# Queries and keys of a 16-head attention split and written to DRAM earlier, their two parts stored once and one of them read twice

## The chip, the core and the metric

One core of a Trainium2 chip runs the kernel. The metric is the device time of one execution in microseconds, median of the runs shown; lower is better. Engines are named TensorE (PE, its weight loads PEld), VectorE (DVE), ScalarE (ACT), GpSimd (POOL) and the queue that issues DMAs (SP).

## What is computed

A tower of a language model over 4 batches of 512 tokens, width 256: two layers of one-head causal attention and MLP, then 16-head causal attention, a top-1 mixture of 8 experts, 16-head linear attention, and a top-2 mixture of 16 experts. The change touches the stage of 16-head attention and the last MLP step before it:

```python
def _L0_attn_ref(x, W_key, W_query, W_value, W_proj):
    ...
    def proj(W):
        return jnp.einsum('btc,oc->bto', x, W).reshape(b, t, h, hd).transpose(0, 2, 1, 3) * inv_sqrt_c
    k = proj(W_key)
    q = proj(W_query)
    v = proj(W_value)
    scores = jnp.einsum('bhqd,bhkd->bhqk', q, k) * hd ** (-0.5)
    scores = jnp.where(causal, scores, -jnp.inf)
    weight = jax.nn.softmax(scores, axis=-1)
    out = jnp.einsum('bhqk,bhkd->bhqd', weight, v)
    ...
h = _L0_tok_ref(...)
h = h + _L0_attn_ref(_layernorm(h, axis=-1), ...)
```

## The kernel before

**Steps.** `SEQ` lists 32 steps (u), a stage for one batch each. Steps 12 to 15 are the second layer's MLP, steps 16 to 19 (`HEADS_FIRST` = 16) the 16-head attention ("heads"), steps 20 to 23 top-1. Each engine runs its own written-out instruction stream, step after step; semaphores tie them. Inside a step an engine also does parts of the next ones: the normalisation (`norm_part` on VectorE with `root` on ScalarE), the turned input (keys T0, T1: transposes on TensorE into a PSUM bank, high part copied by ScalarE, low part subtracted by VectorE) and the projections q0, q1, k0, k1, v0, v1 (a key is one bank of 512 columns). All of these go through two PSUM banks, `ring`, in turn, in the order that `step_keys` and `ring_plan` write down; a key waits until the last user of its bank is drained.

**Precision.** A float32 value is kept as a high and a low part (fp32r), and a product is three matmuls: high by high, high by low, low by high. For scores, the 16 rows of a head's query are stacked as three places (high, low, high) and those of its key as (high, high, low), `STACK` = 48 rows, so that one matmul over 48 rows makes all three.

**The way of queries and keys.** ScalarE writes the high part and VectorE the low part of each key into `stacked` (lines 1414, 1777, 1779). `stack_out(u)` (line 633) waits for all four keys and writes them to the DRAM tensor `stacks` with 12 DMAs, 256 KB each: two sides, two halves, three places, 8 heads by 16 rows each. `group_read(t)` (line 644) reads quad t (4 heads; there are 16 quads, t = 4 (u - 16) + c) into one of four `groups` with 4 DMAs of 48 rows, 768 KB in all. A group's buffer is free when its quad's weights are done.

**A quad.** `fill(g, i)` (line 992) on TensorE does a piece of the weights of quad g // 12 and one of the scores of quad i // 12; a quad has `FILLS` = 12 of them. Scores run `LEAD` = 21 fills ahead: VectorE takes the least score of each row (`scores_least`, line 1895). When a quad's 12 score fills are through, key m (`least_turned`, in TensorE's fill 4 of the quad before) turns the leasts, ScalarE and VectorE split them (line 1904), and `least_out(t)` (line 657) sends them with 4 small DMAs into two more rows of the group, against two rows of ones. The weight matmul (50 rows) then has the least score subtracted, and ScalarE takes its exp (line 1468). The first weight fill of a quad waits for `least_out(t)` (`least_in`), its first score fill for the group (`group_in`). `weigh_heads` multiplies by the values; keys n, y, z scale and project the outputs.

**Order now.** The last MLP step (15) runs up0 to up7, z0, T0, T1, z1, then q0 to k1 and v0, v1 of step 16. In the heads stage `KEY_AT` (line 130) places q0, q1, k0, k1 of the next step in quad 0 after fills 0, 2, 8 and 10 and v0, v1 in quad 2; `TURN_AT` places T0, T1 of the step after it in quad 3. `FIRST_PARTS` (line 292) puts step 17's two norms among the 21 leading fills, `NORM_PARTS` those of the later ones. On SP the order is: wait for z1 of step 15, 8 small DMAs of ones, `stack_out(16)`, group reads 0 to 2, `least_out(0)`; then for each t the group read t + 3, `least_out(t + 1)`, and, in a batch's quad 0, `stack_out` of the next step behind it, and weight loads `load_chunk`.

```python
for t in range(B * QUADS):
    u, c = quad_of(t)
    if c != 1 and t + 3 < B * QUADS:
        group_read(t + 3)
    if t + 1 < B * QUADS:
        least_out(t + 1)
    if c == 0 and same_next(u):
        stack_out(u + 1)
    if c == 1 and t + 3 < B * QUADS:
        group_read(t + 3)
```

## Time and profile before

| | us |
|---|---|
| median of 3 runs | 1289.53 (1286.99 to 1289.85) |
| the profiled execution | 1289.73 |
| its span | 1287.9 |
| TensorE busy in it | 1015.6 (79%) |
| VectorE busy | 738.1 (57%) |
| ScalarE busy | 425.0 (33%) |
| GpSimd busy | 330.7 (26%) |
| mean granted TensorE clock | 0.851 of full speed |

The rows further down come from this one execution. Times in them are microseconds from the span's start. A timeline row is: start, length, engine, line of the kernel, operation, tile written <- tile read, shape, number of instructions merged; in square brackets the idle time of that engine just before, and what ended it. "issue" as a releaser means that the engine waited for nothing that the profile shows. "48*128 48x512" is a matmul of 48 rows by 128 columns of weights over 512 columns. The 16-head stage runs from about 466 to 800 us.

### The profile page before, as it was taken

To read this page: it belongs to the slowest core of one execution; us is meant where nothing else is said; L and a number is where in the kernel's file an instruction comes from. 1 tells how busy PE (TensorE), PEld (TensorE's weight loads), DVE (VectorE), ACT (ScalarE), POOL (GpSimd) and SP (SyncE) were. 2 spreads that over 40 slices of the span, in tenths; PEclk is the share of its full clock that TensorE was granted. 3 is DMA by queue.
4 is the path that set the end of the run, shared out by engine and by line. 5 is a ranking of instruction groups with operands and counts; after the bars stand their busy time and mean duration, and the time that the engine had idled before them with its cause. 6 is when DMAs were issued, how large, how long until landed. Compare 5 with 4: busy or idle time off the path is not lost.

```text
span 1287.9 us, 16260 instructions
## 1 busy us (share of the span) xinstructions
PE 1015.6 (79%) x5748; PEld 795.9 (62%) x5748; DVE 738.1 (57%) x2003; ACT 425.0 (33%) x814; POOL 330.7 (26%) x253
## 2 busy tenths in 40 slices
PE   6788888877788944759696998999987786299993
PEld 5666777766577832434353444777766665289993
DVE  3456666444666616746565660566374556389881
ACT  2223222223222211535454553111313332266661
POOL 6002322133334000122221113000000023668774
PEclk8889999989899985858788766798998886599997
DMA  9240000001000023252524301000000013368764
GB/s 231 84 165 1 1 1 1 1 19 32 1 2 7 1 100 74 73 151 50 164 51 130 70 2 34 1 1 1 1 1 17 17 50 103 97 158 203 186 129 96
DMA packets 55738, 80.69 MB, mean 63 GB/s; under 512 B 7627, under 2 KB 33613, under 8 KB 55377
## 3 DMA queue, kind: packets, MB, share of 16 engines
q1 hardware_dynamic: 47472, 70.11, 18.4%
q0 software_dynamic: 8192, 9.65, 4.8%
q8 instruction: 41, 0.67, 0.2%
q14 instruction: 33, 0.26, 0.1%
HBM read 51.53 MB, written 31.93 MB: 65 GB/s over the span
## 4 chain that ended last, share of the span: by engine, by line
PE 45%; DVE 12%; issue 5%; DMA 4%; SPq 4%; ACT 3%; POOL 1%; POOLq 0%; DVEq 0%; ACTq 0%
PE ring L893 24%; PE s_bank L893 9%; PE pt_bank L893 5%; PE o_bank L893 4%; SPq L641 3%; DVE s_bank L1895 2%; DMA stacks<-stacked 1%; PE pt_bank L1335 1%; DVE xT_hl L1769 1%; DVE stats L1688 1%; DMA group<-stacks 1%; DVE hid_hl L1966 1%; PE ring L920 1%; POOL summed L874 1%; PE ring L1061 1%
## 5 line engine op out<-in xcount | busy, mean ns | idle before, releaser
L893 PE MATMUL ring<-wide_hl,hid_hl 128*128 128x256 f32 x1344 | 182.1, 295 | 29.1 <-DVE hid_hl L1966 22.7
L893 PEld LDWEIGHTS ring<-wide_hl,hid_hl 128*128 128x128 f32 x1344 | 173.0, 200 | 37.1 <-DVE hid_hl L1966 26.8
L1895 DVE CUSTOM_DVE_ANT_0 s_bank<-s_bank,causal 128x512 f32<-128x512 f32 (+3 forms) x256 | 121.3, 511 | 125.3 <-PE s_bank L893 125.1
L893 PE MATMUL s_bank<-group 48*128 48x512 f32 (+7 forms) x384 | 108.3, 450 | 76.7 <-issue 28.6
L893 PEld LDWEIGHTS s_bank<-group 48*128 48x128 f32 (+1 forms) x384 | 56.9, 224 | 129.1 <-DVE least L1895 50.0
L831 POOL TENSOR_SCALAR_AFFINE_SELECT weights<-weights 128x512 f32<-128x512 f32 x64 | 40.9, 651 | 313.7 <-ACT weights L1468 313.7
L807 POOL TENSOR_TENSOR xn<-xn,rows 128x1024 f32<-128x1024 f32 x12 | 45.9, 3828 | 288.8 <-DVE xn L1706 288.8
L893 PE MATMUL ring<-xT_hl,wide_hl 128*128 128x512 f32 x384 | 95.4, 408 | 3.2 <-DVE xT_hl L1769 3.2
L893 PEld LDWEIGHTS ring<-xT_hl,wide_hl 128*128 128x128 f32 x384 | 74.5, 196 | 21.7 <-DVE xT_hl L1769 3.7
L893 PE MATMUL ring<-xT_hl,proj_hl 128*128 128x512 f32 x240 | 76.2, 472 | 13.5 <-DVE xT_hl L1769 13.2
L1397 ACT ACTIVATE xT_hl<-ring 128x512 fp32r<-128x512 f32 x64 | 36.6, 596 | 148.7 <-PE ring L920 148.7
L874 POOL DMA_INDIRECT summed<-probT,target x48 | 76.9, 1601 | 32.8 <-issue 11.6
L1468 ACT ACTIVATE weights<-s_bank 128x512 f32<-128x512 f32 (+1 forms) x96 | 50.3, 524 | 78.8 <-PE s_bank L893 77.2
L1769 DVE TENSOR_TENSOR xT_hl<-ring,xT_hl 128x512 fp32r<-128x512 f32 x64 | 42.5, 686 | 57.2 <-ACT xT_hl L1397 56.8
L1555 ACT ACTIVATE probT<-ring,up_b 128x512 f32<-128x512 f32 x64 | 43.9, 688 | 91.2 <-PE ring L893 84.6
L1468 ACT ACTIVATE weights<-pt_bank 128x512 f32<-128x512 f32 (+1 forms) x96 | 50.7, 528 | 63.6 <-PE pt_bank L893 63.6
L893 PEld LDWEIGHTS ring<-xT_hl,proj_hl 128*128 128x128 f32 x240 | 52.3, 227 | 30.3 <-DVE xT_hl L1769 14.8
L920 PE MATMUL ring<-ident,xn 128*128 128x128 f32 x256 | 42.2, 303 | 33.9 <-DVE xn L1757 13.6
L893 PE MATMUL ring<-proj_hl,xT_hl 128*128 128x256 f32 (+1 forms) x384 | 62.3, 315 | 1.2 <-DVE xT_hl L1769 1.1
L1389 ACT ACTIVATE sd<-mv,eps_c 128x4 f32<-128x4 f32 x32 | 9.5, 297 | 161.5 <-DVE mv L1691 161.5
L893 PE MATMUL pt_bank<-group 50*128 50x512 f32 (+3 forms) x128 | 52.3, 452 | 13.0 <-DVE least L1895 6.3
L893 PEld LDWEIGHTS ring<-proj_hl,xT_hl 128*128 128x128 f32 x384 | 55.3, 192 | 9.7 <-DVE q_hl L1785 2.5
(239 smaller groups left out, 1991.1 us busy)
## 6 DMA issues: line engine op xcount, KB each, us to landing
qk<-in_w_rows SPq DMA_DIRECT2D x32, 512.0 KB, 4.2
stacks<-stacked SPq DMA_DIRECT2D x48, 256.0 KB
group<-stacks SPq DMA_DIRECT2D x64, 192.0 KB, 4.5
slots_x<-kvm SPq DMA_DIRECT2D x20, 256.0 KB, 4.4
probT<-slots_x SPq DMA_DIRECT2D x16, 260.0 KB, 3.6
fold_raw<-in_fold_w SPq DMA_DIRECT2D x2, 1024.0 KB, 6.7
vodd<-in_L_tok_wup SPq DMA_DIRECT2D x4, 512.0 KB, 7.5
vodd<-in_L_tok_wdown SPq DMA_DIRECT2D x4, 512.0 KB, 3.9
```

What stands on the lines that cost most here:

```text
L641: sync.dma_start(stacks[u - HEADS_FIRST, side, 8 * c:8 * c + 8, HD * place_:HD * (place_ + 1), :], stacked[:, side, y, c, :].bitcast(F32)) ...
L807: step(pool.tensor_tensor(out=xn[:, p, :, :], in0=xn[:, p, :, :], in1=row(r), op=ALU.mult))
L831: pool.affine_select(out=cells, in_=cells, compare_op=ALU.is_ge, fill=0.0, base=0, pattern=[[0, 4], [1, P]], channel_multiplier=-1).then_i ...
L874: pool.indirect_dma_start(out=summed, out_offset=bass.IndirectOffsetOnAxis(ap=target[0:n, e, i:i + 1], axis=0), in_=rows_, in_offset=None, ...
L893: return pe.matmul(out, lhsT, rhs, start=start, stop=stop, **kw)
L920: ins = pe.transpose(bank[:, t * P:(t + 1) * P], xn[:, p, t, c * P:(c + 1) * P], ident[:, :])
L1061: ins = pe.transpose(bank[:, qt * P:(qt + 1) * P], sums[:, qt * P:(qt + 1) * P], ident[:, :])
L1397: act.activation(xT_hl[:, 0, p, int(k[1]), :], bank[:, :], ACT.Copy).then_inc(xT_hi, 1)
L1468: act.activation(cells, bank, ACT.Exp, scale=-1.0).then_inc(we_exped, 1)
L1555: act.activation(relu[:, m % 4, :], bank[:, :], ACT.Relu, bias=up_b[:, l, m:m + 1]).then_inc(ring_empty(key), 1)
L1769: dve.tensor_tensor(out=xT_hl[:, 1, p, c, :], in0=bank[:, :], in1=xT_hl[:, 0, p, c, :].bitcast(F32), op=ALU.subtract).then_inc(ring_empty( ...
L1895: ins = dve.tensor_tensor_reduce(out=cells, in0=cells, in1=causal[:, T - w:T], scale=1.0, scalar=3.0e38, op0=ALU.add, op1=ALU.min, accum_o ...
```

## The change

- `stacks` holds two parts (high, low) of 16 rows for each head in place of three places; `stack_out` writes 8 DMAs of 256 KB in place of 12.
- `group_read` reads, for each side and half, both parts as 32 rows and the high part once more as 16 rows: 8 DMAs in place of 4, with the same bytes. For the key side the 32 rows go to places two and three, for the query side to one and two.
- The last MLP step has T0 after up5, T1 after up6, and q0 to k1 of step 16 after up7, ahead of z0 and z1; v0, v1 stay behind z1. VectorE and ScalarE follow, and do step 17's norms in this step's tail.
- In the heads stage T0, T1, q0 to k1 of step 17 lie among the 21 leading fills (`LEAD_AT`), key m0 after fill 13 in place of 17. v0, v1 of the next step lie in quad 0; T0, T1, q0, q1 of the step after it in quad 2 and k0, k1 in quad 3. The norms lie in quads 0 and 1.
- On SP the rows of ones and `stack_out(16)` no longer wait for z1 of step 15 (only those of groups 2 and 3 wait). `stack_out(17)` follows `least_out(0)`, `stack_out(18)` and `(19)` follow `least_out(4)` and `least_out(8)`. Groups 1 and 2 exchange buffers.

```diff
@@ -127,9 +127,11 @@
 HEADS_FIRST = 4 * B
-KEY_AT = {(0, 0): "q0", (0, 2): "q1", (0, 8): "k0", (0, 10): "k1", (2, 8): "v0", (2, 10): "v1"}
+KEY_AT = {(0, 8): "v0", (0, 10): "v1"}
 LAST_AT = {(1, 1): "y0", (1, 2): "y1", (1, 8): "z0", (1, 10): "z1"}
-TURN_AT = {(3, 1): "T0", (3, 8): "T1"}
+AHEAD_AT = {(2, 1): "T0", (2, 3): "T1", (2, 8): "q0", (2, 10): "q1", (3, 0): "k0", (3, 2): "k1"}
+LEAD_AT = {2: "T0", 3: "T1", 6: "q0", 8: "q1", 10: "k0", 12: "k1"}
+LEAST_AT = 13
@@ -150,8 +152,8 @@
         out.append((u + 1, KEY_AT[c, f]))
-    if (c, f) in TURN_AT and same_next(u):
-        out.append((u + 2, TURN_AT[c, f]))
+    if (c, f) in AHEAD_AT and same_next(u) and (stage_of(u + 2) == "heads" or AHEAD_AT[c, f][0] == "T"):
+        out.append((u + 2, AHEAD_AT[c, f]))
     return out
...
@@ -287,9 +292,8 @@
-NORM_PARTS = {(0, 6): 0, (1, 1): 1, (1, 4): 2, (1, 6): 3, (2, 1): 4, (2, 6): 5}
-ROOTS = {(0, 8): 0, (2, 3): 1}
-FIRST_PARTS = {1: 0, 4: 1, 6: 2, 8: 3, 9: 4, 11: 5}
+NORM_PARTS = {(0, 1): 0, (0, 5): 1, (0, 9): 2, (1, 0): 3, (1, 4): 4, (1, 9): 5}
+ROOTS = {(0, 3): 0, (1, 6): 1}
...
@@ -439,7 +443,7 @@
         y_bank = s_bank[0:3] + pt_bank + [o_bank]
-        stacks = nc.dram_tensor("stacks", (B, 2, HEADS, STACK, T), F32, kind="Internal").ap()
+        stacks = nc.dram_tensor("stacks", (B, 2, HEADS, 2, HD, T), F32, kind="Internal").ap()
         slots_x = nc.dram_tensor("slots_x", (SLOTS, ROW), F32, kind="Internal").ap()
@@ -635,10 +639,10 @@
                         drained(sync, (u, f"{n}{c}"))
-                for side, parts in enumerate(((0, 1, 0), (0, 0, 1))):
+                for side in range(2):
                     for c in range(KD):
-                        for place_, y in enumerate(parts):
-                            sync.dma_start(stacks[u - HEADS_FIRST, side, 8 * c:8 * c + 8, HD * place_:HD * (place_ + 1), :],
+                        for y in range(2):
+                            sync.dma_start(stacks[u - HEADS_FIRST, side, 8 * c:8 * c + 8, y, :, :],
                                            stacked[:, side, y, c, :].bitcast(F32)).then_inc(stacked_out, 16)
@@ -647,11 +651,14 @@
                 if c == 0:
-                    sync.wait_ge(stacked_out, 16 * 12 * (u - HEADS_FIRST + 1))
+                    sync.wait_ge(stacked_out, 16 * 8 * (u - HEADS_FIRST + 1))
                 for side in range(2):
                     for hh in range(2):
-                        heads_ = stacks[u - HEADS_FIRST, side, 4 * c:4 * c + 4, :, :].rearrange("(i hh) r t -> hh r i t", hh=2)[hh]
-                        sync.dma_start(groups[t % GROUPS][64 * hh:64 * hh + STACK, side, :, :].bitcast(F32), heads_)\
+                        parts = stacks[u - HEADS_FIRST, side, 4 * c:4 * c + 4, :, :, :].rearrange("(i hh) y d t -> hh (y d) i t", hh=2)[hh]
+                        pair, single = 64 * hh + HD * side, 64 * hh + 2 * HD * (1 - side)
+                        sync.dma_start(groups[t % GROUPS][pair:pair + 2 * HD, side, :, :].bitcast(F32), parts)\
+                            .then_inc(group_in[t % GROUPS], 16)
+                        sync.dma_start(groups[t % GROUPS][single:single + HD, side, :, :].bitcast(F32), parts[0:HD])\
                             .then_inc(group_in[t % GROUPS], 16)
@@ -664,26 +671,34 @@
-            filled(sync, (HEADS_FIRST - 1, "z1"))
-            sync.wait_ge(odd_cleared, 2)
-            for x in range(GROUPS):
+            def ones_out(x):
+
                 for hh in range(2):
...
                     sync.dma_start(rows_.bitcast(F32), vals[1][0:2, 0:2, :].rearrange("p k n -> p (k n)")).then_inc(ones_in, 16)
+
+            sync.wait_ge(odd_cleared, 2)
+            for x in range(2):
+                ones_out(x)
             stack_out(HEADS_FIRST)
-            for t in range(3):
+            for t in range(2):
                 group_read(t)
+            sync.wait_ge(hid_split, hidden_before(HEADS_FIRST))
+            ones_out(2)
+            group_read(2)
+            filled(sync, (HEADS_FIRST - 1, "z1"))
+            ones_out(3)
+            group_read(3)
             least_out(0)
+            stack_out(HEADS_FIRST + 1)
             for t in range(B * QUADS):
                 u, c = quad_of(t)
-                if c != 1 and t + 3 < B * QUADS:
+                if t and t + 3 < B * QUADS:
                     group_read(t + 3)
...
                     least_out(t + 1)
-                if c == 0 and same_next(u):
-                    stack_out(u + 1)
-                if c == 1 and t + 3 < B * QUADS:
-                    group_read(t + 3)
+                if c == QUADS - 1 and stage_of(u + 2) == "heads":
+                    stack_out(u + 2)
                 if t in (0, 1, 2, 4):
...
@@ -1205,10 +1220,9 @@
                             fill(None, i)
-                            if i == 13:
-                                project(u + 1, (u + 1, "T0"))
-                                project(u + 1, (u + 1, "T1"))
-                            if i == 17:
+                            if i in LEAD_AT:
+                                project(u + 1, (u + 1, LEAD_AT[i]))
+                            if i == LEAST_AT:
                                 heads_key((u, "m0"))
@@ -1240,6 +1254,12 @@
                             .then_inc(ring_full, 1)
+                        if u == HEADS_FIRST - 1 and m in (5, 6):
+                            project(u + 1, (u + 1, f"T{m - 5}"))
+                    nxt = prep_keys(u + 1)
+                    if u == HEADS_FIRST - 1:
+                        for key in nxt[2:6]:
+                            project(u + 1, key)
                     if batch_of(u) == 0:
...
@@ -1410,7 +1432,7 @@
                     if batch_of(u) and k == "q0":
-                        act.wait_ge(stacked_out, 16 * 12 * batch_of(u))
+                        act.wait_ge(stacked_out, 16 * 8 * batch_of(u))
                     act.activation(stacked[:, "qk".index(k[0]), 0, c, :], bank[:, :], ACT.Copy,
...
@@ -1938,12 +1968,9 @@
                         scores_least(i)
-                        if i in FIRST_PARTS:
-                            norm_part(u + 1, FIRST_PARTS[i])
-                        if i == 15:
-                            take(u + 1, (u + 1, "T0"))
-                            take(u + 1, (u + 1, "T1"))
-                        if i == 18:
+                        if i - 1 in LEAD_AT:
+                            take(u + 1, (u + 1, LEAD_AT[i - 1]))
+                        if i - 1 == LEAST_AT:
                             least_low((u, "m0"))
@@ -1979,7 +2006,20 @@
                         norm_part(u + 2, m // 2 - 2)
+                    if m in (6, 7) and u == HEADS_FIRST - 1:
+                        take(u + 1, (u + 1, f"T{m - 6}"))
                 low(KF - 1)
+                if u == HEADS_FIRST - 1:
+                    for key in prep_keys(u + 1)[2:6]:
+                        take(u + 1, key)
+                    norm_part(u + 2, 0)
+                    residual(u, "xn", [0])
+                    for n in (1, 2, 3):
+                        norm_part(u + 2, n)
+                    residual(u, "xn", [1])
+                    norm_part(u + 2, 4)
+                    norm_part(u + 2, 5)
+                    return
                 if u == 4 * B - 2:
```

## Rows read from the trace of the kernel before

**Rows 1.** TensorE's waits, 488 to 800 us, by releaser: total us, times, longest.

```profile
PE s_bank L893 <- issue: 28.6, 3, 11.2
...
PE s_bank L893 <- DMA group<-stacks: 23.9, 1, 23.9
...
PE s_bank L893 <- DMA group<-least_hl: 4.7, 2, 3.5
...
PE pt_bank L893 <- DMA group<-stacks: 2.1, 2, 1.9
```

**Rows 2.** Timeline of TensorE, 431 to 590 us, in the form told above.

```profile
431.97 11.36 PE L893 MATMUL ring<-xT_hl,wide_hl 128*128 128x512 f32 x48
...
457.04 6.04 PE L893 MATMUL ring<-xT_hl,proj_hl 128*128 128x512 f32 x24
...
490.06 0.79 PE L893 MATMUL s_bank<-group 48*128 48x512 f32 x2 [23.87 <-DMA group<-stacks]
...
519.74 2.93 PE L893 MATMUL ring<-xT_hl,proj_hl 128*128 128x512 f32 x6
...
537.36 0.49 PE L893 MATMUL s_bank<-group 50*128 50x512 f32 x2
...
559.06 0.76 PE L893 MATMUL s_bank<-group 50*128 50x512 f32 x2 [11.23 <-issue]
...
589.55 0.46 PE L893 MATMUL pt_bank<-group 50*128 50x256 f32 x1 [0.84 <-DMA group<-least_hl]
```

**Rows 3.** Timeline of the SP queue, 440 to 560 us: the time of issuing.

```profile
464.53 14.18 SPq L641 DMA_DIRECT2D stacks<-stacked  x12
...
483.89 5.57 SPq L654 DMA_DIRECT2D group<-stacks  x12
...
537.12 14.16 SPq L641 DMA_DIRECT2D stacks<-stacked  x12
...
552.59 3.08 SPq L664 DMA_DIRECT2D group<-least_hl  x4
```

**Rows 4.** The chain that ended last, 455 to 560 us: start, us, what.

```profile
477.48 6.38 DMA stacks<-stacked
...
485.24 4.78 DMA group<-stacks
```

**Rows 5.** Timelines of ScalarE and VectorE at the end of step 15's up projections.

```profile
443.44 0.69 ACT L1555 ACTIVATE probT<-ring,up_b 128x512 f32<-128x512 f32 x1 [0.71 <-PE ring L893]
...
442.76 0.43 DVE L1975 CAST hid_hl<-probT 128x512 fp32r<-128x512 f32 x1 [0.26 <-ACT probT L1555]
...
443.10 0.69 DVE L1966 TENSOR_TENSOR hid_hl<-probT,hid_hl 128x512 fp32r<-128x512 f32 x1
```

**Rows 6.** Windows: length, busy us by engine, PEclk, DMA share, GB/s.

```profile
476.00:480.00 4.00, 0.00 (x0) 0.00 (x0) 0.00 (x0) 0.00 (x0) 0.00 (x0) 0.50 0.53 203
...
492.00:496.00 4.00, 2.47 (x6) 1.28 (x5) 3.73 (x17) 0.30 (x1) 0.00 (x0) 0.50 1.07 188
...
736.00:740.00 4.00, 4.00 (x26) 1.49 (x26) 1.54 (x5) 1.45 (x3) 0.63 (x1) 0.50 0.22 47
```

**Rows 7.** Timeline of VectorE: the split of m1, m13, m14 and m15 (of 16).

```profile
529.42 0.27 DVE L1904 SCALAR_TENSOR_TENSOR least_hl<-ring,least_hl 16x128 fp32r<-16x128 f32 x1
...
742.01 0.27 DVE L1904 SCALAR_TENSOR_TENSOR least_hl<-ring,least_hl 16x128 fp32r<-16x128 f32 x1
...
760.92 0.27 DVE L1904 SCALAR_TENSOR_TENSOR least_hl<-ring,least_hl 16x128 fp32r<-16x128 f32 x1
...
774.98 0.28 DVE L1904 SCALAR_TENSOR_TENSOR least_hl<-ring,least_hl 16x128 fp32r<-16x128 f32 x1 [3.04 <-ACT least_hl L1488]
```

**Rows 8.** Groups by form, 490-519 us: busy us, mean ns | idle.

```profile
L1688 DVE BATCH_NORM_STATS2 stats<-h 128x6 f32<-128x256 f32 x8 | 2.8, 413 | 0.0
...
L1745 DVE TENSOR_TENSOR h<-h,rows 128x1024 f32<-128x1024 f32 x2 | 2.4, 1222 | 0.0
...
L1706 DVE TENSOR_SCALAR h<-h,mv,rstd 128x256 f32<-128x256 f32 x4 | 1.4, 410 | 0.0
```

33 lines of the change are left out of this document (23 added, 10 removed).

## Prediction

> **What bounds the kernel now.** I read the page first, then the waits of TensorE inside the 16-head stage, then that stage's timelines of TensorE and of the SP queue, and last the chain. On the page TensorE is the busiest engine, so the question is where its missing time lies. Between 488 and 800 us the waits have two kinds of entry that are not pacing by another engine: one wait of 23.9 us for the first group read, and three called "issue" (nothing visible released them), 28.6 us in total, with 2.1 us more for later group reads [rows 1]. The timeline places them. The MLP step before the stage ends with the projections at 457.04 (24 matmuls of q0 to k1, 6.04 us, 1.51 each key) and then v0, v1 (3.1 us, to 466.2); then TensorE stands until 490.06, and again for 11.23 us before 559.06 [rows 2]. The SP queue tells why: 12 writes of `stacks` from 464.53 (14.18 us to issue), group reads only from 483.89; then a second `stack_out` from 537.12, and only behind it the four small `least_out` DMAs at 552.59 [rows 3]. `fill` can't begin a quad's weights before these land, so TensorE restarts at 559.06, 6.5 us after their first issue. The other two "issue" waits have this shape. So the stage is bound by the order and length of one queue at four places, and elsewhere by TensorE with VectorE close behind.
>
> **Entry: the chain to the first group read.** It is k1 split, 12 writes issued, last write landed (the last wait is 6.38 us), reads issued, read landed 4.78 us after its last issue [rows 4]. From the first write issue at 464.53 to the first read issue at 483.89 is 19.4 us.
> Step one, the keys are projected before z0 and z1. The up projections run from 431.97 at 1.42 us each (11.36/8) [rows 2], so up5 ends at 440.5. T0, up6, T1, up7 now share two ring banks. T1 needs T0's bank, and VectorE takes T0 only after up6's relu (0.69), a cast (0.43) and a subtraction (0.69), and itself needs as long as that subtraction [rows 5]: up6 ends 442.7, T1 can start at about 445.3. The same delay comes once more between up7 and q0, which starts near 449.9. That is 5.2 us of new TensorE gaps against 1.0 at these transposes now. Four keys at 1.51 end at 455.9, split 1.4 later: `stack_out` starts at 457.3 in place of 464.5, 7.2 us sooner.
> Step two, 8 writes in place of 12. The late writes cost 1.2 us each to issue, and the write stretch moved 203 GB/s [rows 6], so 4 x 256 KB less is 5.2 us by bytes and 4.9 by issue: 14.5 us in place of 19.4, landed at 471.8.
> Step three, 8 reads in place of 4 per group with the same 768 KB. A read issue is 5.57/12 = 0.46 us [rows 3], so the last one is issued 1.8 us later; by bytes a group is 4.1 us at 188 GB/s [rows 6]. No row shows a read of 16 partitions; between no extra (6.1 us from first issue to landing) and each single read adding a full issue plus 0.5 us (9 us), I take 7.2, near the rows of the same kind. TensorE starts at 479.0. Its own work, 455.9 + 12 for z0 and z1 (the 13.7 us from 443.3 to 457.0 less two transposes and their gaps) + 3.1 for v0, v1, ends at 471, so the entry still waits for the read, 8 us, and the order of z, v costs nothing. **Gain at the entry: 490.1 - 479.0 = 11 us.**
> The trace shows the writes on half of the 16 engines (share 0.53) and the reads on all (1.07) [rows 6]. The Trainium skill, "DMA: Bandwidth & Descriptors", section "Why a DMA increments its semaphore by 16 and not by 1", says that a transfer runs on the largest count up to 16 that divides both sides' slowest dimension. By it the new writes (8 heads outermost) stay on 8 engines and the reads of 32 and 16 rows get 16, so a single read isn't slow, which agrees with the value taken above and speaks against the slow rival below.
>
> **Lead-in: from the first score to m1.** Now 490.06 to 529.42, 39.4 us [rows 2, 7]. Removed from VectorE's path: the norms of step 17, stats 2.8 + affine 2.4 + two scalings of 1.4 = 8.0 us [rows 8]. They move into the MLP step's tail, where VectorE has nothing else between the last split of k1 and the first score and TensorE waits anyway; without that cover they would cost the 8.0 again. The second norm needs z1 (468), and with its two roots on ScalarE ends near 474, before 479. Removed too: the 3.5 us wait for `least_out` [rows 1], because m0 moves from fill 17 to 13. Seven fills at 0.8 us cover its 2.7 us of issue and 1.8 us of landing. Added: k0 and k1 (q0 and q1 are in this stretch already, at fills 0 and 2), 2.93 us each by the key at 519.74, at 1.2 GHz, against 1.51 at 2.4 GHz [rows 2]; the clock was 0.50 here, and a part hides behind VectorE, so 5.0 (ends 3.0 and 5.9). Sum 39.4 - 8.0 - 3.5 + 5.0 = 32.9, m1 at 511.9: **6.5 us more**, 17.5 in all.
>
> **The quads from m1 to m15.** 529.42 to 774.98 is 245.6 us [rows 7]. In the new order `stack_out` comes behind `least_out(0)`, `least_out(4)` and `least_out(8)`. What is queued behind it on SP: after the first, `least_out(1)`; after the others, `group_read(t+3)` and the next `least_out`. With x the moment an m is split, writes are issued from x+3 to x+11 and land by x+17.4; the group read's 4.1 us of bytes make x+20 to 21. The next m comes at about x+14 (760.92 to 774.98 [rows 7]), in a quad whose fills 8 and 10 carry v0 and v1, so its weights are due 8 us later (529.42 to 537.36 in today's quad 0, which carries k0 and k1 there [rows 2, 7]), x+22. It fits by 1 us; in the lead-in there is no group read and it fits by 2 or more. The group read itself is due only 15 fills after it may start. So the 28.6 + 2.1 us of [rows 1] go. The next latest thing is what limits other quads now: `least_out` lands 0.84 us late at 589.55 [rows 2] where a fast quad ends, and table loads of ScalarE around the norms' roots, whose number is unchanged. Both stay. On SP a quad now needs 8 x 0.46 = 3.7 for reads (1.8 more), 2.7 for `least_out` and 10/4 = 2.5 for writes, 9 of some 15 us: hidden. k0 and k1 of step 17 left this stretch, 3.0 us. Norms, T, q and k of later steps change quads, not amount, so nothing. Sum 30.7 + 3.0 = **33.7 us**, ends 24 (three waits of 3 us stay) and 42 (low clock after each wait goes too).
>
> **The clock** is the unknown. The granted clock is 0.50 after every wait, but also at 736 to 740 with TensorE busy all of it [rows 6]. A quad at the low clock takes 18.9 us (742.01 to 760.92) against 14.1 for the next, whose clock came back [rows 7], 4.8 more. Fewer waits should raise the clock, less projection work in batch 2 should lower it. I book zero. The Trainium skill, "TensorE: Matmul & The Clock Gate", part 1, puts the ramp below 1% of a typical span. That would be 13 us at most here, either way: 1225 to 1251; this trace, at 0.50 in full work, doesn't support so tight a bound.
>
> **Sum.** The profiled execution took 1289.73 (span 1287.9 and 1.8 around it), 0.2 above the median of 1289.53, so no correction. 1289.7 - 11 - 6.5 - 33.7 = 1238.5, said as **1238 us**. Behind the stage all is shifted and unchanged.
>
> **Rivals.**
> - The clock stays low more: three to four quads more at 4.8 us, in batch 2 above all, which then resembles batch 3. For it: [rows 7]; against: the idle stretches that went. 1255. Chance 0.14.
> - The clock is better: the waits' recovery and two low stretches vanish, 2 x 4.8: 1228. Chance 0.10.
> - The queue keeps a hole: `least_out(5)` and `(9)` land behind writes and reads, since 1 us is a small reserve, and the entry's reads come late too: 3 x 5 to 6 us, 1255. Against: the writes are a third fewer and follow the small DMAs that were late. Chance 0.10.
> - **Slower:** the single reads of 16 partitions use one engine. At 188/16 = 11.75 GB/s, 64 KB take 5.6 us, four of them 22.3 us per group on that engine. Then every quad takes 22.3 in place of 17.5 (245.6/14, waits included), 14 x 4.8 = 67 more, less 17.5: 1339. It decides from 17.5 + 17.5/14 = 18.8 us per group. Against: 2 KB rows, and reads of 48 partitions kept all engines busy. Chance 0.03.
> - The change does little, because another wait stood behind the three: 1289. Against: TensorE restarts at 559.06 right behind these DMAs [rows 2, 3], so nothing later held it. Chance 0.01.
>
> **How the numbers follow.** The forecast has 0.62, with its own range 1229 to 1247: the first read 6.1 to 9 us (+-1.5), the lead-in's ends (+-2) and the quads' 24 to 42 (+10, -8), which are unlikely to meet at one end. Below it lies 0.10 near 1228, above it 0.24 near 1255, half of it inside. So 1226 to 1255 leaves out two in ten. Faster by over 0.2% (2.6 us, what a measurement of this kernel tells from no change): 0.62 + 0.14 + 0.10 + 0.10 = 0.96; within it 0.01; slower 0.03.
>
> **What would show it.** Profile after: 32 writes of `stacks`, 128 group reads; the first write near 457, TensorE's wait before the first score about 8 us in place of 23.9; norms of step 17 ahead of that score; m1 near 512; no "issue" wait over 2 us in the quads; m15 near 724. Wrong if the wait at a quad with v0, v1 is over 3 us behind `least_out`, if a group read's landing is over 15 us, if T1 or q0 opens gaps much above 2.6 us, or if the stretches at 0.50 grow.

## The result, and the profile after

The changed kernel took **1256.86 us** (median of 4 runs, 1254.0 to 1261.76) against 1289.69 for the kernel before beside it (4 runs): ratio 0.9751, interval 0.9719 to 0.9783. The forecast was 1238 with a range of 1226 to 1255, so the gain of 2.5% is real and 32.8 us in place of 51.7, over a third smaller than forecast. The profiled execution took 1256.93, span 1255.1, mean granted clock 0.853. Ratios here and below are of fast executions alone: one run of f4 (1264.58 us) and one of the kernel before beside g0 to g3 (1299.54) were in a slower state of the chip and don't enter them.

I read the same views in the same order. First the page: TensorE's and VectorE's rows, and the DMA issues of `stacks`.

```profile
PE 1023.5 (82%) x5748; PEld 801.6 (64%) x5748; DVE 729.5 (58%) x2003; ACT 425.9 (34%) x814; POOL 336.2 (27%) x253
...
stacks<-stacked SPq DMA_DIRECT2D x32, 256.0 KB
...
group<-stacks SPq DMA_DIRECT2D x64, 128.0 KB, 2.9
...
group<-stacks SPq DMA_DIRECT2D x64, 64.0 KB, 2.9
```

There are as many matmuls as before, 5748, but they take 1023.5 us of TensorE in place of 1015.6. The reads of 16 rows land as quickly as those of 32, 2.9 us.

TensorE's waits, 440 to 770 us (to be set beside [rows 1]; the stage starts earlier now and so does the stretch):

```profile
PE s_bank L908 <- DVE least L1925: 16.4, 31, 1.6
...
PE s_bank L908 <- DMA group<-stacks: 7.7, 1, 7.7
PE pt_bank L908 <- DVE least L1925: 7.4, 11, 1.2
PE ring L1076 <- DVE xT_hl L1799: 3.2, 3, 1.1
PE ring L908 <- DVE xT_hl L1799: 2.7, 1, 2.7
PE ring L935 <- DVE xT_hl L1799: 2.5, 1, 2.5
...
PE s_bank L908 <- issue: 0.3, 1, 0.3
```

The 23.9 us wait is 7.7, the 28.6 us of "issue" are 0.5 (0.3 here and 0.2 on `pt_bank`), and no wait for a later group read is left. In their place stand many short waits: "least" above all, 3.2 us on a `ring` bank that VectorE still holds with T1 (L1076, the turned sums of key n), and two new ones of 2.5 and 2.7 us ahead of the stage. The timeline of TensorE shows where the last two are and what follows them (to be set beside [rows 2]):

```profile
434.87 1.33 PE L908 MATMUL ring<-xT_hl,wide_hl 128*128 128x512 f32 x5
...
448.44 0.66 PE L935 MATMUL ring<-ident,xn 128*128 128x128 f32 x4 [2.50 <-DVE xT_hl L1799]
448.85 2.59 PE L908 MATMUL ring<-xT_hl,wide_hl 128*128 128x512 f32 x6
454.14 8.54 PE L908 MATMUL ring<-xT_hl,proj_hl 128*128 128x512 f32 x24 [2.70 <-DVE xT_hl L1799]
462.51 11.48 PE L908 MATMUL ring<-wide_hl,hid_hl 128*128 128x256 f32 x96
...
484.53 0.80 PE L908 MATMUL s_bank<-group 48*128 48x512 f32 x2 [7.70 <-DMA group<-stacks]
...
508.51 0.76 PE L908 MATMUL s_bank<-group 50*128 50x512 f32 x2 [0.40 <-DMA group<-least_hl]
```

The first row is the start of up0. Then come T1, up7, q0 to k1, z0 and z1, the first score, and the first weights of quad 0, which wait 0.40 us for `least_out`. The windows in and behind the two gaps and over the stretch from m1 to m15 (columns as in [rows 6]):

```profile
446.00:448.00 2.00, 0.00 (x0) 0.00 (x0) 1.25 (x3) 0.69 (x1) 0.00 (x0) 1.00 0.00 0
449.50:454.50 5.00, 2.30 (x6) 1.38 (x5) 2.23 (x4) 0.91 (x2) 0.00 (x0) 0.50 0.00 0
454.50:459.00 4.50, 4.50 (x12) 3.44 (x12) 0.69 (x1) 0.60 (x1) 0.00 (x0) 0.50 0.02 5
459.50:462.00 2.50, 2.49 (x11) 1.74 (x10) 1.02 (x2) 1.20 (x2) 0.00 (x0) 1.00 0.00 0
...
517.04:740.33 223.29, 195.75 (x1175) 101.64 (x1167) 148.77 (x571) 117.39 (x238) 48.38 (x64) 0.78 0.27 75
```

In the first gap the granted clock is still 1.00. It falls once, between 449.0 and 449.5, when TensorE is at work again on up7; it stays at its lower level, 1.2 GHz, through the second gap and most of the four keys, and is back at 1.00 from 459.5. The SP queue and the splits of m1 and m15 (to be set beside [rows 3] and [rows 7]):

```profile
464.13 9.11 SPq L645 DMA_DIRECT2D stacks<-stacked  x8
...
504.55 2.68 SPq L671 DMA_DIRECT2D group<-least_hl  x4
507.40 8.35 SPq L645 DMA_DIRECT2D stacks<-stacked  x8
517.35 2.70 SPq L671 DMA_DIRECT2D group<-least_hl  x4
```

```profile
517.04 0.27 DVE L1934 SCALAR_TENSOR_TENSOR least_hl<-ring,least_hl 16x128 fp32r<-16x128 f32 x1
...
740.33 0.28 DVE L1934 SCALAR_TENSOR_TENSOR least_hl<-ring,least_hl 16x128 fp32r<-16x128 f32 x1 [3.05 <-ACT least_hl L1510]
```

The small DMAs of `least_out` go out ahead of the writes, and the next ones right behind them. The profiled times by the prediction's own steps, with a second profile of the same kernel (`g0_changed_again`, below) beside it:

| stretch | before | forecast | after | g0 |
|---|---|---|---|---|
| start of up0 | 431.97 | 431.97 | 434.87 | 432.23 |
| up0 to first write | 32.56 | 25.3 | 29.26 | 29.26 |
| first write to first score | 25.53 | 21.7 | 20.40 | 20.24 |
| first score to m1 | 39.4 | 32.9 | 32.5 | 32.6 |
| m1 to m15 | 245.6 | 211.9 | 223.3 | 223.5 |
| after m15 | 512.9 | 512.9 | 514.8 | 512.9 |

So the miss of 18.4 us is: 2.9 of start and 1.9 at the end, which the second profile of identical code doesn't repeat (up0 within 0.3 us of before, the end within 0.1), 2.6 at the entry and **11.4 in the quads**, less 0.4 in the lead-in.

### The profile page after: what moved, and what is told of

It is laid out like the page before. It is cut to its first block, busy times and chain, and to the rows that moved or that the text cites. A ratio compares the mean times of both kernels' runs of the same rounds, so it can differ in the third digit from the quotient of the medians.

```text
span 1255.1 us, 16307 instructions
## 1 busy us (share of the span) xinstructions
PE 1023.5 (82%) x5748; PEld 801.6 (64%) x5748; DVE 729.5 (58%) x2003; ACT 425.9 (34%) x814; POOL 336.2 (27%) x253
## 4 chain that ended last, share of the span: by engine, by line
PE 43%; DVE 11%; POOL 5%; issue 5%; ACT 4%; DMA 3%; SPq 1%; POOLq 0%; DVEq 0%; ACTq 0%
PE ring L908 21%; PE s_bank L908 8%; PE pt_bank L908 7%; POOL summed L889 4%; PE o_bank L908 4%; DVE s_bank L1925 2%; DMA summed<-probT,target 1%; DVE hid_hl L1993 1%; DVE xT_hl L1799 1%; PE ring L935 1%; DVE stats L1718 1%; PE ring L1076 1%; DVE xn L1736 1%; POOL wide_hl L879 1%; DVE hid_hl L2002 1%
## 5 line engine op out<-in xcount | busy, mean ns | idle before, releaser
L908 PE MATMUL ring<-wide_hl,hid_hl 128*128 128x256 f32 x1344 | 185.9, 299 | 27.5 <-DVE hid_hl L1993 21.8
L908 PEld LDWEIGHTS ring<-wide_hl,hid_hl 128*128 128x128 f32 x1344 | 177.4, 205 | 34.9 <-DVE hid_hl L1993 25.4
L908 PE MATMUL s_bank<-group 48*128 48x128 f32 (+7 forms) x384 | 105.2, 455 | 34.2 <-DVE least L1925 16.4
L889 POOL DMA_INDIRECT summed<-probT,target x48 | 83.7, 1743 | 28.3 <-issue 13.0
L1419 ACT ACTIVATE xT_hl<-ring 128x512 fp32r<-128x512 f32 x64 | 36.9, 596 | 155.3 <-PE ring L935 155.0
L935 PEld LDWEIGHTS ring<-ident,xn 128*128 128x128 f32 x256 | 32.9, 158 | 43.9 <-issue 33.3
L1993 DVE TENSOR_TENSOR hid_hl<-probT,hid_hl 128x512 fp32r<-128x512 f32 x64 | 59.7, 941 | 0.0
```

Source lines behind the costliest of these rows:

```text
L889: pool.indirect_dma_start(out=summed, out_offset=bass.IndirectOffsetOnAxis(ap=target[0:n, e, i:i + 1], axis=0), in_=rows_, in_offset=None, ...
L908: return pe.matmul(out, lhsT, rhs, start=start, stop=stop, **kw)
L935: ins = pe.transpose(bank[:, t * P:(t + 1) * P], xn[:, p, t, c * P:(c + 1) * P], ident[:, :])
L1419: act.activation(xT_hl[:, 0, p, int(k[1]), :], bank[:, :], ACT.Copy).then_inc(xT_hi, 1)
L1993: dve.tensor_tensor(out=hid_hl[:, 1, m, :], in0=relu[:, m % 4, :], in1=hid_hl[:, 0, m, :].bitcast(F32), op=ALU.subtract).then_inc(hid_spli ...
```

## The experiments

Each row of the table stands for one kernel (e1 to e4, f1 to f5, g0 to g3 and h0 to h3 ran on four chips, beside the kernel before with medians of 1290.61, 1294.82, 1286.90 and 1294.30; so kernels of different chips are compared by ratio, and since a ratio differs from the quotient of the two medians by up to 0.5%, ratios that lie closer than that tell nothing); "busy" is TensorE's between m1 and m15, "idle" the rest of that stretch. The matmuls there are the same 1175 in all kernels with the new order, except in f4 (f5's trace holds 1171, though its edit leaves TensorE alone).

| kernel | median (range) | ratio (interval) | up0 to first write | m1 to m15 | busy | idle |
|---|---|---|---|---|---|---|
| before | 1289.69 | | 32.56 | 245.6 | 196.7 | 48.9 |
| changed | 1256.86 | 0.9751 | 29.26 | 223.3 | 195.8 | 27.5 |
| g0 | 1254.63 | 0.9724 (0.9668 to 0.9781) | 29.26 | 223.5 | 195.4 | 28.1 |
| e1 | 1241.04 (1238.68 to 1247.43) | 0.9616 (0.9569 to 0.9663) | 21.34 | 218.4 | 189.2 | 29.2 |
| e2 | 1248.95 | 0.9664 (0.9608 to 0.972) | 29.20 | 213.4 | 186.7 | 26.7 |
| e3 | 1268.42 | 0.9809 (0.9771 to 0.9846) | 32.57 | 234.7 | 197.8 | 36.9 |
| e4 | 1275.59 (1264.76 to 1281.62) | 0.9839 (0.9777 to 0.9901) | 29.26 | 244.5 | 210.7 | 33.8 |
| f1 | 1249.39 | 0.9638 (0.9565 to 0.9712) | 25.89 | 222.1 | 194.4 | 27.8 |
| f2 | 1265.41 | 0.9774 (0.9713 to 0.9836) | 40.45 | 224.7 | 197.5 | 27.1 |
| f4 | 1250.70 (1245.72 to 1254.83) | 0.9659 (0.9574 to 0.9743) | 29.26 | 225.7 | 202.5 | 23.2 |
| f5 | 1255.47 | 0.9724 (0.9647 to 0.9801) | 29.17 | 225.2 | 198.0 | 27.2 |
| g1 | 1244.64 (1234.61 to 1250.38) | 0.9625 (0.9546 to 0.9703) | 21.34 | 222.0 | 196.7 | 25.3 |
| g2 | 1243.81 (1237.57 to 1246.49) | 0.9645 (0.9587 to 0.9702) | 21.32 | 223.7 | 195.0 | 28.6 |
| g3 | 1257.05 (1256.61 to 1258.34) | 0.9744 (0.9687 to 0.98) | 21.33 | 225.7 | 197.3 | 28.3 |
| h0 (= e1) | 1243.01 (1239.62 to 1247.68) | 0.961 (0.9573 to 0.9647) | 21.35 | 223.8 | 194.1 | 29.7 |
| h1 | 1252.65 (1242.96 to 1259.51) | 0.9704 (0.9647 to 0.9761) | 21.34 | 216.7 | 186.0 | 30.7 |
| h2 | 1257.12 (1251.48 to 1263.59) | 0.9706 (0.967 to 0.9743) | 21.35 | 242.4 | 208.7 | 33.7 |
| h3 | 1260.73 (1258.58 to 1265.69) | 0.9756 (0.9723 to 0.979) | 29.27 | 228.7 | 195.4 | 33.3 |

**e1_take_early**: VectorE takes T0 and T1 ahead of the up projection's split in place of behind it, so that the ring bank comes free.

```diff
                 for m in range(KF):
+                    if m in (6, 7) and u == HEADS_FIRST - 1:
+                        take(u + 1, (u + 1, f"T{m - 6}"))
                     drained(dve, (u, f"up{m}"))
...
-                    if m in (6, 7) and u == HEADS_FIRST - 1:
-                        take(u + 1, (u + 1, f"T{m - 6}"))
```

> Changed kernel, but in the last MLP step VectorE takes T0 and T1 ahead of the cast of up6 and up7, not behind the cast and the subtraction. Theory A (the two gaps of 2.5 and 2.7 us before T1 and q0 come from the ring bank that VectorE frees late, and the clock that falls in them makes up7 and the four keys slower, 2.59 for 1.42 and 8.54 for 6.04 us): both gaps go under 1 us, the keys take 6.0 us, first write of stacks 22 to 23 us after the start of up0 in place of 29.3, time about 6 to 7 us less, 1250. Rival (the keys are slow and late whatever VectorE does, or the writes' landing sets the entry): first write moves by less than 3 us, time within 2 us of 1257.

Its timeline of TensorE, up7 and the four keys:

```profile
444.18 1.66 PE L908 MATMUL ring<-xT_hl,wide_hl 128*128 128x512 f32 x6
446.05 6.12 PE L908 MATMUL ring<-xT_hl,proj_hl 128*128 128x512 f32 x24 [0.20 <-DVE xT_hl L1799]
```

Both gaps went, and with them the slow projections: up7 takes 1.66 in place of 2.59, the four keys 6.12 in place of 8.54. The first write is 7.9 us sooner, on both chips (h0). The profile of e1 (1238.68) is 13.8 us below g0's (1252.46): 7.9 at the first score, 0.6 in the lead-in, 5.1 in the quads, 0.2 behind. The quads' part didn't repeat: in h0, the same kernel, they take 223.8, as in g0. **Both medians of it, 1241.04 and 1243.01, are the lowest here: its ratio lies below that of both kernels, by 1.1% to 1.4% below the changed one's.**

> The kernel of e1_take_early once more, on the chip of the next three. If the granted clock's pattern goes with the stream of instructions, as it did between the two profiles of the changed kernel (195.8 and 195.4 us of TensorE's busy time between m1 and m15), that busy time is 189 to 190 us here too and the stretch 218 to 219. If 189.2 was that execution's own or that chip's, it is 193 to 197 and the stretch 222 to 226. Ratio 0.960 to 0.966 either way.

Windows of e1 and of h0 from m1 to m15, one and the same kernel:

```profile
505.87:724.26 218.39, 189.18 (x1175) 98.08 (x1167) 149.19 (x572) 117.06 (x238) 48.52 (x64) 0.81 0.27 77
```

```profile
510.12:733.91 223.79, 194.14 (x1175) 101.15 (x1167) 148.84 (x572) 117.13 (x238) 48.44 (x64) 0.78 0.26 75
```

The idle time repeats (29.2 and 29.7), the busy time doesn't: 5.0 us go with the granted clock, 0.81 against 0.78. So from here on a difference in busy time below some 5 us, and more where a kernel has one profile, says nothing of its edit; **idle time is the number to compare.** It has a spread too. Eight profiles have the same instructions in this stretch: four with the late take of T (changed, g0, f1, f2) are idle for 27.1 to 28.1 us, four with the early one (e1, h0, g2, g3) for 28.3 to 29.7. An edit that moves idle time by 1 us or so isn't told from none. Nor are the medians free of it: behind m15, where no kernel differs from another, the profiles take 506.0 to 516.1 us.

**f1_filled_gaps**: ten matmuls, whose result nobody reads, in each gap (behind up6 and behind up7), on a bank that is free there.

```diff
+                        if u == HEADS_FIRST - 1 and m in (6, 7):
+                            for i in range(10):
+                                mm(s_bank[0][:, :], up_w[0][:, 0, 0:P], xT_of(p, 0, slice(0, T))[0], True, True)
                         if u == HEADS_FIRST - 1 and m in (5, 6):
                             project(u + 1, (u + 1, f"T{m - 5}"))
```

> Changed kernel, with ten matmuls that nothing reads (512 columns, 0.216 us each at full clock) put on TensorE ahead of T1 and ten ahead of q0, in the two gaps. Theory A (in the gaps the clock falls, and that, not the gaps' own length, makes up7 and the keys slower): up7 takes 1.4 to 1.7 us, the four keys 6.0 to 6.1 in place of 8.54, first write of stacks 25.5 to 26.5 us after up0 begins in place of 29.3, though T1 and q0 can't start sooner; time 3.5 us less, and up to 5 more if the quads' clock follows, 1249 to 1254. Rival (the keys are slow because VectorE or the ring holds them): keys 8 us or more, time 1257 or above.

```profile
446.16 2.49 PE L908 MATMUL s_bank<-xT_hl,wide_hl 128*128 128x512 f32 x10
...
449.23 1.65 PE L908 MATMUL ring<-xT_hl,wide_hl 128*128 128x512 f32 x6
450.72 2.50 PE L908 MATMUL s_bank<-xT_hl,wide_hl 128*128 128x512 f32 x10
453.58 6.12 PE L908 MATMUL ring<-xT_hl,proj_hl 128*128 128x512 f32 x24 [0.37 <-DVE xT_hl L1802]
```

The gaps are as long as before and full; the granted clock is 1.00 from 446 to 460 us, up7 takes 1.65 and the keys 6.12, the values of e1, and the first write is 3.4 us sooner. So of the 7.9 us of e1, 3.4 are the clock behind the gaps and 4.5 the gaps.

**f2_keys_behind_z**: q0 to k1 of step 16 behind z0 and z1 again; VectorE and ScalarE follow, so that the residuals and the first four norm parts come ahead of the keys there. Everything else is as in the changed kernel.

```diff
-        return own(*[f"up{m}" for m in range(6)]) + nxt[:1] + own("up6") + nxt[1:2] + own("up7") + nxt[2:6] + own("z0", "z1") + nxt[6:]
+        return own(*[f"up{m}" for m in range(6)]) + nxt[:1] + own("up6") + nxt[1:2] + own("up7", "z0", "z1") + nxt[2:]
...
```

> Changed kernel with q0 to k1 of step 16 back behind z0 and z1 of the last MLP step; all else kept. Theory A (the keys' place is worth what the chain of writes and reads saves): first write 7 us later, 36 us after up0, first score 7 us later, time 1264. Rival (the entry is bound by the reads and the small DMAs, so the place of the keys is hidden): within 3 us of 1257.

```profile
451.81 14.06 PE L908 MATMUL ring<-wide_hl,hid_hl 128*128 128x256 f32 x96 [2.50 <-DVE xT_hl L1796]
...
493.16 0.79 PE L908 MATMUL s_bank<-group 48*128 48x512 f32 x2 [18.31 <-DMA group<-stacks]
```

The first write comes 40.45 us behind up0 (36 expected), the first score 10.7 later than in the changed kernel, seen from up0, and the median is 16.0 above that of f1 on the same chip, with a first write 14.6 later. The slow matmuls are z0 and z1 now (14.06 in place of 11.48); the keys behind them are at full speed: the clock's price falls on whatever stands behind the gaps. So the keys' place is worth 11.2 us at the first write (40.45 against 29.26), not the 7 expected.

**e3_store_once_alone** and **e4_store_thrice** split the change in two: the first is the kernel before with `stacks` in two parts (8 writes, 8 reads a group), the second the changed kernel with three places (12 writes, 4 reads a group). The cut shows e3's edit; e4's is the same one backwards.

```diff
-stacks = nc.dram_tensor("stacks", (B, 2, HEADS, STACK, T), ...)
+stacks = nc.dram_tensor("stacks", (B, 2, HEADS, 2, HD, T), ...)
...
-                for side, parts in enumerate(((0, 1, 0), (0, 0, 1))):
-                        for place_, y in enumerate(parts):
+                for side in range(2):
+                        for y in range(2):
```

> The kernel before with only the storing changed: 8 writes for a batch in place of 12 and 8 reads in place of 4, all orders as before. Theory A (the length of the queue sets all four waits, 5 us a time): entry wait 23.9 to about 20, each of the three waits in the quads 5 us shorter, time 1290 - 4 - 15 = 1271, with a range of 1268 to 1276. Rival (doubled read issues and the order cancel it): within 5 us of 1290.

> The changed kernel with only the storing undone: 12 writes and 4 reads, all new orders kept. Theory A (behind the new order the writes are hidden in the quads and bound only the entry): entry 4 us longer, quads within 3 us, time 1257 + 4 = 1261, up to 1264. Rival (the order alone leaves no reserve, the later small DMAs stay late by 3 to 5 us at three places): 1270 or more.

TensorE's waits in e3 and then in e4, 488 to 800 us:

```profile
PE s_bank L896 <- DMA group<-stacks: 18.7, 1, 18.7
PE s_bank L896 <- issue: 15.8, 3, 6.8
```

```profile
PE s_bank L905 <- issue: 6.7, 2, 4.3
```

Storing once, alone, shortens the first wait by 5.2 us (23.9 to 18.7) and the three "issue" waits by 12.8 (28.6 to 15.8); the order alone leaves 6.7 in two waits (and 0.4 in a third). The first of these on the SP queue and on TensorE in e4:

```profile
508.60 2.68 SPq L668 DMA_DIRECT2D group<-least_hl  x4
511.46 13.93 SPq L645 DMA_DIRECT2D stacks<-stacked  x12
525.43 3.75 SPq L668 DMA_DIRECT2D group<-least_hl  x4
```

```profile
531.71 0.47 PE L905 MATMUL s_bank<-group 50*128 50x512 f32 x2 [2.40 <-issue]
```

That is `least_out` of the next m behind 13.93 us of writes, the rival of the forecast that the queue keeps a hole, come true once the third write is there. The parts alone are worth 1.9% and 1.6%, together 2.5%: they share the three waits. (Of e4's 21.2 us more between m1 and m15, 14.9 are busy time at a granted clock of 0.71, so its idle time says more than its ratio.) They also split the miss. Take from the idle time of m1 to m15 what is put down to "issue" and to group reads: before 48.9 - 30.7 = 18.2; e3 36.9 - 15.8 - 2.7 (a group read) = 18.4; e4 33.8 - 7.1 = 26.7; changed 27.5 - 0.5 = 27.0, g0 27.9. **The 9 us of new short waits came with the new order, and not with the storing**; and e3 lost 12.8 us of long waits without any of them, so they aren't the price of a shorter wait as such.

One rival is left by this pair. In the kernel before and in e3 three long waits stand (in e3 still 5.1 to 6.8 us each), in which VectorE may have got ahead; with the new order they are gone or nearly so, and short waits may only come to light that they had covered. Idle time other than "issue" and group reads, by the intervals between two m's, before and after: 4.6 and 8.3 us in the three that held the long waits (behind m2, m6 and m10), 4.7 and 10.7 in those behind m4, m8 and m12, 9.0 and 8.1 in the other eight. The two sides aren't cleanly apart, since waits for ScalarE of 1.5 us left the first three for the second; without ScalarE's the first three grow by 6.7 us. So the rival could hold for a good part of the 9 us; no run separates it from the places of the work.

**e2_thin_norms** and **g1_early_thin**: the norms of steps 18 and 19, which VectorE does between its items of the first two batches' quads, on 16 of the 256 columns, so that most of their computation is left out; in the changed kernel and in e1. The norms of steps 20 and 21, which lie in the quads of the last two, stay whole.

```diff
-                    step(dve.bn_stats(stats[:, n % 2, t, :], h[:, b * TT + t, :]))
+                    step(dve.bn_stats(stats[:, n % 2, t, :], h[:, b * TT + t, 0:(HD if u in (18, 19) else D)]))
...
+                    n_ = HD if u in (18, 19) else D
```

> Changed kernel, with the normalisations ahead of steps 18 and 19 done on 16 of 256 columns, so that part of the computation is left out; all instructions, waits and DMAs stay. Theory A (VectorE's norm work, packed into quads 0 and 1 of a batch, is what TensorE waits for in the place of the three long waits): TensorE's waits on VectorE's least between m1 and m15 fall from 19 to under 11 us and the time by 8 to 12, to 1245 to 1249. Rival (the quads are slow by TensorE's clock, which falls by its own pattern, or by ScalarE's table loads): time less by under 4 us, 1253 to 1257, stretches at 0.50 as before.

> T0 and T1 taken early as in e1_take_early, and the norms of steps 18 and 19 on 16 of 256 columns as in e2_thin_norms, so part of the computation is left out. Theory A (VectorE's norms in quads 0 and 1 cost by themselves): m1 to m15 under 213, time 6 or more below that of e1_take_early's 1241, so 1235 or less. Theory B (e2's gain in the quads came from the clock's pattern, which the early take had changed just as well, 218 and 213): m1 to m15 215 to 218, time 1238 to 1241.

Windows of e2 and of g1 from m1 to m15:

```profile
516.51:729.88 213.37, 186.67 (x1175) 97.65 (x1167) 140.93 (x571) 117.02 (x238) 48.38 (x64) 0.81 0.28 79
```

```profile
507.99:729.99 222.00, 196.70 (x1175) 102.40 (x1167) 140.96 (x572) 116.97 (x238) 48.23 (x64) 0.77 0.26 76
```

Eight us less of VectorE (148.8 to 140.9) took 0.8 to 1.4 us off the idle time in e2 and 3.9 to 4.4 in g1; the waits for "least" in e2 are 16.8 us against 19.0, not below 11 as expected. Beside the spread above only g1's is clear of no effect. So the arithmetic of these two norms is at most some 4 of the 9 us; that of the norms of steps 20 and 21 wasn't tried, and the intervals behind m8 and m12 are idle for 3.4 and 3.6 us in e2, for 3.6 each in the changed kernel. The busy times, 186.7 and 196.7 with one edit, go with the clock (0.81 and 0.77) and are no effect of it: e2's 1248.95 us lie in the range that theory A named, but by busy time, and g1's stretch of 222.0 us is outside what either theory named.

**f4_twice_in_quads**: every weights matmul of quads 0 and 1 from fill 4 on is done twice, 86 more in the stretch.

```diff
+                        if wt % QUADS < 2 and g % FILLS >= 4:
+                            mm(we_bank[g % 2][:, c0:c0 + T - kt * P], ...)
                         ins = mm(we_bank...
```

> Changed kernel, where in quads 0 and 1 of each batch TensorE does the weight matmuls of fills 4 to 11 twice: 1.3 us more work a quad at full clock and 2.6 at half, 10 to 21 us in all. Theory A (these quads are held by small waits on VectorE, so that the work is hidden, and TensorE's little activity there lets its clock fall): granted clock in m1 to m15 rises above 0.80 and the time stays within 4 us of 1257 or falls. Rival (TensorE is the bound in them and the clock doesn't answer to activity): 8 to 15 us more, 1265 to 1272.

TensorE is busy 6.7 us longer, the clock's share in it, and idle 4.3 to 4.9 shorter; the stretch is 2.4 longer and the ratio not worse. A good part of matmul work added there is hidden in the short waits. That the ratio isn't worse proves less: the profile of f4 is 8.8 us shorter than the changed kernel's behind m15, where nothing differs. The granted clock was 0.79, not above 0.80 as theory A had it.

**f5_no_table_loads**: ScalarE's two roots of steps 18 and 19 as a copy, which need no other table.

> Changed kernel, with ScalarE's square roots for the norms of steps 18 and 19 replaced by a copy, so that no table is loaded for them (part of the computation is changed); 8 loads of 1.28 us go. Theory A (each small wait of TensorE in the quads costs more than its length, since the clock falls with it): the three waits of 1.5 us go and the time falls by 6 to 10, 1247 to 1251. Rival (they cost their length or are hidden): 0 to 4 us less, 1253 to 1257.

```profile
648.57 0.79 PE L908 MATMUL s_bank<-group 50*128 50x384 f32 x3 [1.53 <-ACT weights L1491]
```

Eight loads went, six of them between m1 and m15, where ScalarE's busy time fell by 8.5 us. The waits for ScalarE fell from 4.6 to 3.1 us, the idle time by 0.3, the ratio by 0.3% at most. But of three waits of 1.5 us the edit took away only one: the other two, as in this row, stand right behind the loads for the roots of steps 20 and 21 (at 644.92 and 706.55), which it left. In the interval where the one went, idle time fell from 3.6 to 2.8 us, so those loads cost little or nothing that shows; the others weren't tried.

**g0_changed_again** is the changed kernel once more.

> The changed kernel once more, beside the three below, as their baseline on one chip. What stays open is how far the same instructions vary in the quads: by theory A (clock pattern by chance of timing) m1 to m15 differs by up to 5 us between profiles of one instruction stream; by theory B (it is fixed by the placing) it is 223 us again within 1. Time 1257 by both.

Its stretch repeats within 0.2 us, busy and idle within 0.6. After this pair I took the clock's pattern for a property of the instruction stream; h0 took that back.

**h1_k1_later, h2_k0_k1_later and h3_changed_k_later** test the last suspect, that q0, q1, k0 and k1 lie bunched in one interval between two m's and the next holds none: k1, or k0 and k1, go into the next; h1 and h2 on e1, h3 on the changed kernel.

```diff
-AHEAD_AT = {(2, 1): "T0", (2, 3): "T1", (2, 8): "q0", (2, 10): "q1", (3, 0): "k0", (3, 2): "k1"}
+AHEAD_AT = {(2, 1): "T0", (2, 3): "T1", (2, 8): "q0", (2, 10): "q1", (3, 5): "k0", (3, 7): "k1"}
```

(h1: k0 stays, k1 at (3, 6).)

> e1 with k1 of the step after next behind fill 6 of quad 3 in place of fill 2, so that the interval from one m to the next that holds q0, q1, k0 and k1 (twice, m3 to m4 and m7 to m8) gives one of them to the following interval, which holds none. Theory A (bunching): TensorE paces the interval with four projections (0.3 us idle in the changed kernel) and VectorE the one behind it (3.6 us idle), so a projection of 1.65 us disappears in the second: the stretch from m1 to m15 is 2 to 3.5 us shorter than h0's and its idle time 2 to 3.5 lower. Theory B (the short waits come from handshakes, wherever the projections are): the two intervals trade 1.7 us and the stretch stays within 1 us.

> As h1 but k0 behind fill 5 and k1 behind fill 7 of quad 3. Theory A: both projections, 3.3 us, fill the 3.6 us of the next interval, twice: the stretch from m1 to m15 is 4 to 6.6 us shorter than h0's, idle time 23 to 25 in place of 29. Theory B: within 1.5 us. A rival against both: the 8 writes start 5 fills later on SP, and the small DMAs of the next m but one, behind them, land late: an issue wait of 1 to 3 us in the next quad but one, twice, and the gain is given back.

> The changed kernel with the same move of k0 and k1 as h2. Theory A: idle time between m1 and m15 of 27.5 us goes to 22 to 24, the stretch from 223.4 to 217 to 220, which would settle about half of the prediction's miss in the quads on the bunching of the four projections. Theory B: 27 to 28 and 222 to 225.

TensorE's waits in h3 from m1 to m15:

```profile
PE s_bank L908 <- DVE least L1925: 11.8, 21, 1.7
PE pt_bank L908 <- DVE least L1925: 8.3, 14, 1.2
...
PE ring L908 <- DVE stacked L1809: 3.1, 2, 1.5
```

Idle time rose, by 1.0 to 1.5 us in h1, 4.0 to 4.5 in h2 and 5.2 to 5.7 in h3; "least" is 20.1 in h3 (19.0 and 19.9 in the two profiles of the changed kernel), and the later keys add waits for their ring bank. The ratios of h1 and h2 are 1.0% above h0's beside them (h1's interval touches h0's, h2's doesn't), that of h3 0.1% to 0.3% above the changed kernel's. Both theories' numbers are missed, the bunching by its sign: less of it didn't lower the idle time in any of the three.

**g2_early_warm**: e1, and 30 matmuls ahead of the first score, whose result nobody reads.

> T0 and T1 taken early, and 30 matmuls that nothing reads (6.5 us at full clock) on TensorE in its wait ahead of the first score. Theory A (the clock that the entry wait has lowered slows the lead-in, 32.5 us from the first score to m1): the first keys of the lead-in take 1.7 us in place of 2.9, first score to m1 28 to 30 us, time 3 to 5 less than 1241. Rival (VectorE paces the lead-in): 32 us, time 1241.

```profile
466.01 7.16 PE L908 MATMUL s_bank<-xT_hl,proj_hl 128*128 128x512 f32 x30
473.16 0.50 PE L908 MATMUL s_bank<-group 48*128 48x512 f32 x2
...
478.20 0.79 PE L908 MATMUL s_bank<-group 48*128 48x384 f32 x2 [0.82 <-DVE least L1927]
478.92 2.92 PE L908 MATMUL ring<-xT_hl,proj_hl 128*128 128x512 f32 x6
```

The first scores run at full clock (0.50 in place of 0.80 in the changed kernel), but after the 0.82 us wait for VectorE the key takes 2.92 again, and the lead-in is 30.8 us in place of 32.0 (33.4 in h0). The waits in the lead-in are for VectorE's leasts, as the rival had it; a warm start is worth 1.2 us there and nothing in the median against e1.

**g3_early_norms_in_lead**: e1, with step 17's norms back in the lead-in (and ScalarE's two roots with them).

```diff
                         scores_least(i)
+                        if i == 0:
+                            for n in range(6):
+                                norm_part(u + 1, n)
```

> T0 and T1 taken early, and the norms of step 17 back among the leading scores, after the first. Theory A (moving them into the wait took 8 us off the path, as forecast): first score to m1 40 us in place of 32.5, time 1249. Rival (TensorE's projections would have hidden them): under 35 us and 1244 or less.

From the first score (475.03) to m1 (516.80) it is 41.8 us in place of e1's 32.0: 9.7, where 8.0 were priced (8.4 beside h0's 33.4); the ratio is 1.3% above e1's.

## Why the prediction missed

**Right.** The three "issue" waits and the later group reads went, as the order on SP was said to bring about. The reserve of 1 us held in the changed kernel; in h0 one "issue" wait of 1.9 us shows how small it is. The reads of 16 rows aren't slow, which ended the slower rival, and from the first write to the first score it was 20.4 us where 21.7 were booked. The lead-in took 32.5 for 32.9: the norms there were worth 9.7 (g3) for 8.0, so the other terms together cost 1.3 more than booked. The two gaps were 2.50 and 2.70 us for 2.6 each. The weights of quad 0 waited 0.40 us for `least_out`.

**The step that failed is "Norms, T, q and k of later steps change quads, not amount, so nothing"**, and with it that 30.7 us of waits are worth 30.7. Of the 33.7 us booked, 22.3 came: idle time gave 21.4 (48.9 to 27.5) for the 30.7, and busy time 0.9 (196.7 to 195.8, within the clock's spread) for the 3.0 of k0 and k1. The waits of before between m1 and m15

```profile
PE pt_bank L893 <- DVE least L1895: 5.4, 12, 0.8
PE s_bank L893 <- DVE least L1895: 4.1, 12, 0.6
```

stand against those of after:

```profile
PE s_bank L908 <- DVE least L1925: 11.6, 22, 1.6
PE pt_bank L908 <- DVE least L1925: 7.4, 11, 1.2
```

9.5 and 19.0 us. Beside them stand 3.2 us of a kind that wasn't there before, on the bank that T1 holds since T0 and T1 lie in quad 2; 2.5 us of waits for `least_out` went. Equal amount is not equal cost. The pair e3 and e4 puts the 9 us on the new order. What in the order does it stays open in the main: the arithmetic of the norms of steps 18 and 19 is at most some 4 us (e2, g1), the table loads for their roots little or nothing (f5), and the bunching of the keys isn't it (h1 to h3). The place of T and of v0 and v1, the norms and roots of steps 20 and 21, and the rival that the long waits had covered short ones were not tried. That TensorE and VectorE hand each other banks at nearly one pace, so that the places of the work decide how often TensorE stands, fits the rows and isn't shown by a run. No rival of the prediction named these waits.

**The second failed step is the 7.2 us at the entry: `stack_out` starts 3.3 us sooner after up0 (32.56 to 29.26).** The gaps were priced by their length and not by the clock behind them, although the prediction had read 0.50 behind waits and used it in the lead-in. (That it is 0.50 after every wait is read too widely: from m1 to m2 the kernel before waits 1.4 us in all, at a granted clock of 1.00.) f1 shows 3.4 us of it; the miss from up0 to the first write is 3.96. It also took as given that VectorE takes T behind the split, which e1 shows was free to change.

**The clock in the quads** was booked at zero, and between before and after it came to about that. But the rivals held its unknown at 10 to 19 us, and streams with the same 1175 matmuls took from 186.0 (h1) to 210.7 us (e4). The Trainium skill's bound ("TensorE: Matmul & The Clock Gate", part 1: the ramp is below 1% of a typical span), which the prediction turned into 13 us, isn't borne out here. One kernel's two executions (e1, h0) differ by 5.0 us, but e4's stream lies 14.9 above the changed kernel's. And with two levels, 1.00 and 0.50, a mean granted clock of 0.78 puts 98 of the 223.3 us at the lower one, at least 71 of them busy (98 less the 27.5 idle); six matmuls over 512 columns take 2.93 us there and 1.66 at the upper one, so the lower clock costs some 30 us of busy time in this stretch alone (an estimate; part of it may hide behind other engines). The rival "the clock stays low more" named a time near the result by something that didn't happen: the clock of the stretch was 0.77 before and 0.78 after.

## What to carry over

When a long wait goes because work is reordered, book more short waits between the two busiest engines as a cost: here those for "least" doubled, and 9 of 31 us didn't come. Price a new gap on TensorE by its length and by the slower matmuls behind it, and look first whether the engine that closes it could take that step earlier; two moved lines (e1) brought over 1%. A queue that mixes bulk writes with small urgent DMAs needs both the order and fewer bytes: each alone left 6.7 and 15.8 of 28.6 us.
